# Attention over queries: values of four heads side by side in a column group, batches in row halves with a bank each, one output product per tile

## The chip, the cores and the metric

The kernel runs on one core of one Trainium2 chip. The metric is the device time of one execution in microseconds (us); lower is better. The engines named below are TensorE (PE in the profile; its weight loads are PEld), VectorE (DVE), ScalarE (ACT), GpSimd (POOL) and the queue that issues DMAs (SP).

## The reference

A transformer of four layers works on `x` of shape (64, 64, 128): 64 batches of 64 positions, 128 channels. Each layer adds a cross attention over a context and then a feed-forward part, both on the layer-normalised `x`. All numbers are float32. The change is in the attention of the third layer, which has 16 heads of 8 channels and whose softmax goes over the queries (`axis=1`), not over the keys:

```python
q = (queries @ Wq + bq).reshape(N, L, H, D)     # H = 16, D = 8
k = (keys @ Wk + bk).reshape(N, S, H, D)
v = (values @ Wv + bv).reshape(N, S, H, D)
sm = jnp.einsum('nlhd,nshd->nlhs', q, k) / math.sqrt(D)
sm = jax.nn.softmax(sm, axis=1)
attn = jnp.einsum('nlhs,nshd->nlhd', sm, v).reshape(N, L, H * D)
return attn @ Wo + bo
```

Since each key has a sum of its own over the queries, the kernel divides the value rows by that sum and leaves the exponentials as they are.

## The kernel before, in words

The stages run one after the other with a barrier between them: first attention and experts, second attention (`attn1`, over keys), an fp8 product, the third layer's attention (`attn2`), its experts, and a last attention with experts. `narrow_attention` writes both `attn1` and `attn2`; for `attn2` it is called with `over_keys=False`, and only those branches concern us. `x` is held as 32 tiles of 128 rows; a tile is two batches of 64 positions. Two tiles are a duo, and 16 duos go through a software pipeline that is unrolled in full: `body(s)` is called for each step s from 0 to 20 on every engine, and each engine runs its own instructions in that order. In step s, the duo numbers are s for the normalised input (x_back), p = s - 1 for the projections, b = s - 2 for scores, maxima, exponentials and values, c = s - 3 for the sums and the scaling of the values, a = s - 4 for heads and output product, and f = s - 5 for the add to `x`. Engines wait for each other by semaphores only.

TensorE's order within a step is what matters most: `scores(b)` (L1219, into banks 0 to 3), `project(p)` (L1290, L1291), `turn_top(b, 0)` (L1227, transposes the negated maxima of the first half), `attend_over_queries(a)` (L1340, the heads), `turn_top(b, 1)`, `lower(b, 0)` and `lower(b, 1)` (L1236, which add the negated maxima to the scores in the banks), `values(b)` (L1302), `outputs(a)` (L1281), `x_back(s)` (L1253). The next step's scores wait for the exponentials of this one (`exped`), because they use the same banks.

A float32 matmul shows in the trace as two records, each with a weight load of its own; a transpose (L1253) as one. A shape such as 128*32 stands for the rows and columns of the weights; matmuls whose weights lie in different parts of the array can run side by side.

- Heads before: in a tile t, the 16 heads are eight pairs f = 4 g + j. For each pair and each head x of it, the weights are 128 rows (the keys of both batches) by 32 columns of `v_bd`: 16 columns per batch, of which a head fills its own 8 and zeros the rest. The two heads accumulate in 32 rows of one bank. That is 2 x 2 x 2 x 4 = 32 matmuls a duo with 64 moving columns, all into bank 4.
- ScalarE copies that bank to `heads_t` (L1156, 128x256) between its copies of the transposed maxima (`take_top`, L1117, which comes from bank 5 for the first half and bank 7 for the second).
- Output product before: the rows of `heads_t` hold both batches, so the weights are masked per batch (`rows_w`, four multiplications on VectorE at the start, L976), and each tile takes two groups by two batches, eight matmuls a duo, into bank 7, columns 256 to 511. It waits for the add of the duo before (`added`).
- VectorE: `take_outputs(f)` (L1020, the add, and statistics L1091), `tops(b)` (L1013, two reductions of 128x1024), `sums(c)` (L1026, L1028, reciprocal L1032), `bias_values(b)` (L1049).
- GpSimd: `add_halves(c)` (L928), `base(a)` (L906), `spread_columns(p)` (L919), `scale_values(c)` (L940, two instructions, one per batch, that write a value times its reciprocal into `v_bd`).
- ScalarE: `x_t` (L1128), `normalise(s)` (L1110), `col_t` (L1145), `take_top(b, 0)`, `row_t` (L1150), `heads_t`, `take_top(b, 1)`, two exponentials (L1163).

## Time and profile before

| | us |
|---|---|
| median of 3 runs (1610.71 to 1612.11) | 1610.94 |
| the profiled execution | 1618.33 |
| its span | 1616.5 |
| TensorE busy (share of the span) | 1340.1 (83%) |
| VectorE busy | 1013.4 (63%) |
| ScalarE busy | 890.2 (55%) |
| GpSimd busy | 572.1 (35%) |
| heads, L1340: 1024 records | 18.8 |
| output product, L1281: 256 records | 18.4 |

The span is that of the instructions of one execution; the time around it is 1.8 us. Busy time is the time in which at least one instruction of the engine or group runs, so records that overlap count once. The median of the timed runs lies below the profiled execution.

### The profile page before, as it was taken

The numbers are of one execution on the slowest core, as the hardware profiler recorded it, in microseconds if no ns is written. First come the engines' busy times: TensorE is split into PE (matmuls) and PEld (weight loads), VectorE is DVE, ScalarE is ACT, GpSimd is POOL, SyncE is SP. The second block draws the span as 40 slices with busy tenths as digits, with TensorE's granted clock in tenths as the row PEclk, the third lists the DMA queues.
The fourth block names the chain that finished last, engine by engine and source line by source line (L and its number), as shares of the span: only waits on it lengthen the run. The fifth ranks groups of instructions, "written<-read, shape, count | busy, mean of one in ns | idle before, by whom it ended". The sixth has DMA issues, their size and how long they took to land. (4 is left out here: it accounts for less than half of the span.)

```text
span 1616.5 us, 43634 instructions
## 1 busy us (share of the span) xinstructions
PE 1340.1 (83%) x17135; PEld 1131.7 (70%) x17143; DVE 1013.4 (63%) x2679; ACT 890.2 (55%) x2064; POOL 572.1 (35%) x553
## 2 busy tenths in 40 slices
PE   6999999989999979963899669995187888768884
PEld 5888999867888958851455449994066666768783
DVE  7798997744433349978678674553386776533335
ACT  4666666534444549975566246662155555326663
POOL 3343343400000023415566136654523333344552
PEclk8999999999999989975999879997587777889997
DMA  6411100099950004300000102221101100012225
GB/s 188 177 32 29 37 19 3 2 144 185 154 70 1 1 19 130 117 2 0 28 19 12 54 19 67 70 64 56 41 26 31 31 28 22 25 46 73 71 64 173
DMA packets 148826, 94.14 MB, mean 58 GB/s; under 512 B 56240, under 2 KB 136624, under 8 KB 148112
## 3 DMA queue, kind: packets, MB, share of 16 engines
q1 hardware_dynamic: 139984, 73.51, 20.7%
q0 software_dynamic: 8640, 17.84, 3.6%
q8 instruction: 138, 2.26, 0.6%
q14 instruction: 64, 0.52, 0.1%
HBM read 51.32 MB, written 39.99 MB: 56 GB/s over the span
## 5 line engine op out<-in xcount | busy, mean ns | idle before, releaser
L1756 POOL DMA_INDIRECT moe_x_rows<-moe_rows,moe_source x71 | 87.7, 1235 | 92.0 <-DVE moe_source L1848 51.5
L2463 DVE TENSOR_TENSOR moe_hidden<-banks,moe_gate 128x256 f32<-128x256 f32 x103 | 43.1, 423 | 106.1 <-ACT moe_gate L2682 87.3
L439 POOL TENSOR_TENSOR wide_probs<-wide_probs,wide_key_mask 128x512 f32<-128x512 f32 x44 | 64.6, 1489 | 121.7 <-ACT wide_probs L623 121.7
L919 POOL TENSOR_TENSOR attn_col_bd<-attn_col_t,group_mask_sb 128x1024 f32<-128x1024 f32 x32 | 60.7, 1896 | 108.3 <-ACT attn_row_t L1150 108.3
L2271 POOL DMA_INDIRECT moe_results<-moe_y_rows,moe_until_blocks x71 | 68.9, 971 | 82.1 <-DVE moe_y_rows L2475 59.8
L889 POOL MEMSET attn_v_bd<- 128x576 f32 x2 | 1.2, 615 | 250.9 <-POOLq L168 250.9
L2076 POOL DMA_INDIRECT moe_rows<-moe_xhat,moe_slot x64 | 62.4, 974 | 74.6 <-DVE moe_slot L2399 55.9
L2682 ACT ACTIVATE moe_gate<-banks 128x256 f32<-128x256 f32 x103 | 39.8, 394 | 81.9 <-PE banks L2906 60.4
L2906 PE MATMUL banks<-moe_xb_t,moe_until_blocks 128*128 128x128 f32 x568 | 78.0, 281 | 0.5 <-issue 0.5
L2226 POOL DMA_INDIRECT moe_until_blocks<-moe_results,moe_slot x64 | 61.6, 962 | 43.5 <-POOLq L168 25.4
L3301 ACT ACTIVATE moe_router<-banks,moe_rb_sb 128x512 f32<-128x512 f32 x64 | 41.5, 689 | 63.1 <-PE banks L3434 45.4
L2906 PEld LDWEIGHTS banks<-moe_xb_t,moe_until_blocks 128*128 128x128 f32 x568 | 70.7, 196 | 0.8 <-issue 0.8
L600 ACT COPY wide_wv_sb<-banks 128x512 f32<-128x512 f32 x64 | 34.4, 590 | 54.4 <-PE banks L767 54.4
L730 PEld LDWEIGHTS banks<-wide_wo_sb,wide_wv_sb 128*128 128x128 f32 x512 | 61.7, 192 | 3.1 <-issue 0.9
L2675 ACT COPY moe_until_blocks<-moe_pack_sb 128x768 f32 x71 | 59.8, 843 | 6.7 <-issue 6.7
L730 PE MATMUL banks<-wide_wo_sb,wide_wv_sb 128*128 128x128 f32 x512 | 62.4, 275 | 0.7 <-ACT wide_wv_sb L600 0.7
L2918 PE MATMUL banks<-moe_until_blocks,moe_hidden 128*128 128x128 f32 x284 | 45.6, 284 | 19.3 <-DVE moe_y_rows L2475 19.3
L2867 PE MATMUL banks<-attn_v_bd,moe_until_back 128*64 128x18 f32 x1024 | 41.3, 220 | 24.0 <-issue 16.1
L2867 PEld LDWEIGHTS banks<-attn_v_bd,moe_until_back 128*64 128x64 f32 x1024 | 37.5, 147 | 32.1 <-issue 23.2
L2446 DVE TENSOR_REDUCE attn_top<-banks 128x8 f32<-128x512 f32 x64 | 43.3, 683 | 26.2 <-remote 13.8
L523 DVE TENSOR_REDUCE wide_top<-banks 128x8 f32<-128x512 f32 x64 | 41.1, 683 | 21.9 <-PE banks L695 21.9
L3429 PE MATMUL banks<-moe_router_high,joined_rw_high 128*128 128x512 f32 x128 | 52.7, 412 | 1.6 <-DVE moe_router_high L3242 1.4
(464 smaller groups left out, 4390.0 us busy)
## 6 DMA issues: line engine op xcount, KB each, us to landing
moe_rows<-route_empty_sb SPq DMA_DIRECT2D x8, 2624.0 KB, 22.0
attn_ctx<-in_ctx_t SPq DMA_DIRECT2D x48, 128.0 KB, 2.0
moe_until_blocks<-moe_rows SPq DMA_DIRECT2D x71, 66.0 KB
moe_pack_sb<-in_moe_pack SPq DMA_DIRECT2D x8, 578.0 KB, 4.0
moe_results<-moe_y_rows SPq DMA_DIRECT2D x71, 64.0 KB, 1.5
moe_w_sb<-in_moe_w SPq DMA_DIRECT2D x2, 2048.0 KB, 7.2
moe_until_back<-moe_results SPq DMA_DIRECT2D x16, 256.0 KB, 6.1
moe_pack_sb<-in_moe_pack SPq DMA_DIRECT2D x9, 384.0 KB, 4.6
```

The lines of the kernel that those rows point to most:

```text
L439: nc.gpsimd.tensor_tensor(some, some, keys, ALU.mult).then_inc(masked, 1)
L730: ins = nc.tensor.matmul(y_bank[:, t * P:(t + 1) * P], heads_t[:, 2 * t + f], w["wide_wo"][:, 2 * (d % GROUP) + f], start=(d % GROUP == 0 ...
L919: nc.gpsimd.tensor_tensor(col_bd[:], col_t[u.parity][:].unsqueeze(1).to_broadcast(shape), w["group_mask"][:].unsqueeze(2).to_broadcast(sha ...
L1756: nc.gpsimd.indirect_dma_start(x_rows[b % GATHERS][:], None, rows, bass.IndirectOffsetOnAxis(ap=source[:, b:b + 1], axis=0)).then_inc(gath ...
L2076: nc.gpsimd.indirect_dma_start(core.rows, bass.IndirectOffsetOnAxis(ap=self.slot[:, k, at:at + 1], axis=0), self.xhat[:, at], None).then_i ...
L2226: nc.gpsimd.indirect_dma_start(y_back[:, k, t], None, core.results2, bass.IndirectOffsetOnAxis(ap=core.slot2[:, k, t:t + 1], axis=0)).then ...
L2271: nc.gpsimd.indirect_dma_start(results, bass.IndirectOffsetOnAxis(ap=x_rows[b % LOADS][:, P:P + 1].bitcast(U32), axis=0), y_rows[b % GATHE ...
L2675: nc.scalar.copy(staged[b % STAGED][:], w["moe3_pack"][:, bass.ds(e, 1), :].rearrange("p a c -> p (a c)")).then_inc(staged_w, 1)
L2867: ins = nc.tensor.matmul(h_bank[half(b), at:at + 2 * (hd + 1)], probs_t[t][:, f, half(b)], v_bd[u % 2][:, t, b, f].rearrange("p h d -> p ( ...
L2906: ins = nc.tensor.matmul(hid_bank[m % DEEP][:, k * P:(k + 1) * P], weights[:, k * P:(k + 1) * P], rhs, start=True, stop=True)
L2918: ins = nc.tensor.matmul(y_bank[m % 2][:, 0:P], hidden[m % DEEP][:, f], weights[:, at:at + P], start=(f == 0), stop=(f == nf - 1))
L3429: nc.tensor.matmul(bank[:], rw2_high[:, f, at], router1_high[:, f], start=(f == 0), stop=False)
```

## The change

1. `v_bd` is laid out by tile t, column group j and head q of four. The weights of a head are now 64 rows (the keys of one batch) by 32 columns: four heads side by side with 8 columns each, of which the head fills its own and zeros the rest. The four heads of a group accumulate in 32 rows. Each batch has its own half of the rows and its own bank (4 and 7). That is 2 x 4 x 4 x 2 = 64 matmuls a duo with 64 moving columns.
2. So the rows of the heads are the 128 channels in order, and the columns are the positions of one batch. ScalarE copies two banks (128x128 each) into one `heads_t`, with both batches side by side.
3. The output product is one matmul of 128x128 for each tile with `Wo` as it is; the masked weights, their mask and the doubled rows of `Wo` go.
4. GpSimd scales the values of both batches in one instruction of 128 partitions; the semaphore `scaled` counts one for each duo.
5. Both halves of the transposed maxima go to bank 5, in different rows.
6. The wait for the add of the duo before moves from the output product to the heads, which now write to bank 7.

```diff
-            v_bd = [sb(f"v_bd{n}", [P, 2, PAIRS, 2, 2, 2, hd]) for n in range(2)]
+            v_bd = [sb(f"v_bd{n}", [P, 2, 4, 4, 4, hd]) for n in range(2)]
             heads_t = sb("heads_t", [P, 2, 2, SEQ])
-            rows_w = sb("rows_w", [P, 2, 2, P])
...
+        h_half = [core.bank[4], core.bank[7]]
-        top_bank = [core.bank[5], core.bank[7]]
+        top_bank = core.bank[5]
...
-                    for b in range(2):
-                        rows = slice(SEQ * b, SEQ * b + SEQ)
-                        if b == 1:
-                            pool.wait_ge(scaled, u.at(2, 1))
-                        own = v_bd[u.parity][rows].rearrange("p t f x b h d -> p (t f) (x b h) d")[:, :, 2 * b:2 * b + 6:5]
-                        nc.gpsimd.tensor_tensor(
-                            own, v_biased[u.parity][rows].rearrange("p t (f h d) -> p (t f) h d", h=2, d=hd),
-                            inverse[rows].rearrange("p (f h) -> p f h", h=2).unsqueeze(3)
-                            .to_broadcast([SEQ, 2 * PAIRS, 2, hd]), ALU.mult).then_inc(scaled, 1)
-                    pool.wait_ge(scaled, u.at(2, 2))
+                    own = v_bd[u.parity][:].rearrange("p t j q a d -> p (t j) (q a) d")[:, :, 0:16:5]
+                    nc.gpsimd.tensor_tensor(
+                        own, v_biased[u.parity][:].rearrange("p t (j q d) -> p (t j) q d", q=4, d=hd),
+                        inverse[:].rearrange("p (n q) -> p n q", q=4).unsqueeze(3).to_broadcast([P, 8, 4, hd]), ALU.mult
+                    ).then_inc(scaled, 1)
+                    pool.wait_ge(scaled, u.at(1, 1))
...
-                    nc.vector.memset(top[:], 0.0)
-                    for g in range(2):
-                        for b in range(2):
-                            ins = nc.vector.tensor_scalar(rows_w[:, g, b], w[name + "_wo"][:, g],
-                                                          w["block_mask"][:, b:b + 1], None, ALU.mult)
-                    ins.then_inc(weighted, 1)
+                    nc.vector.memset(top[:], 0.0).then_inc(weighted, 1)
...
-                        nc.scalar.copy(heads_t[:].rearrange("p t g q -> p (t g q)"), h_bank[:, 0:4 * SEQ]).then_inc(ht_taken, 1)
+                        for b2 in range(2):
+                            ins = nc.scalar.copy(heads_t[:, :, b2], h_half[b2][:, 0:P].rearrange("p (t q) -> p t q", t=2))
+                        ins.then_inc(ht_taken, 1)
...
                         if u.past(1):
                             pe.wait_ge(added, u.at(1, 0))
                         for t in range(2):
-                            for g in range(2):
-                                for b in range(2):
-                                    ins = nc.tensor.matmul(y_bank[half(b), 256 + t * P:256 + (t + 1) * P],
-                                                           heads_t[:, t, g], rows_w[:, g, b], start=(g == 0), stop=(g == 1))
+                            ins = nc.tensor.matmul(y_of(t), heads_t[:, t].rearrange("p b q -> p (b q)"), w[name + "_wo"][:],
+                                                   start=True, stop=True)
...
-                    pe.wait_ge(scaled, u.at(2, 2))
+                    pe.wait_ge(scaled, u.at(1, 1))
                     if u.past(1):
                         pe.wait_ge(ht_taken, u.at(1, 0))
+                        pe.wait_ge(added, u.at(1, 0))
                     for t in range(2):
-                        for g in range(2):
-                            for x in range(2):
-                                for j in range(4):
-                                    f = 4 * g + j
+                        for q in range(4):
+                            for j in range(4):
+                                for b in range(2):
                                     ins = nc.tensor.matmul(
-                                        h_bank[32 * j:32 * j + 32, (2 * t + g) * SEQ:(2 * t + g + 1) * SEQ],
-                                        v_bd[u.parity][:, t, f, x].rearrange("p b h d -> p (b h d)"),
-                                        probs[u.parity][:, t, 2 * f + x], start=(x == 0), stop=(x == 1))
+                                        h_half[b][32 * j:32 * j + 32, t * SEQ:(t + 1) * SEQ],
+                                        v_bd[u.parity][half(b), t, j, q].rearrange("p a d -> p (a d)"),
+                                        probs[u.parity][half(b), t, 4 * j + q], start=(q == 0), stop=(q == 3))
                     ins.then_inc(headed, 1)
...
```

## Rows read from the trace of the kernel before

**Rows 1.** Busy time by stretch, steady part: us, busy and (instructions) of each engine, clock.

```profile
core 0: us, PE busy (x) PEld busy (x) DVE busy (x) ACT busy (x) POOL busy (x), PEclk, DMA share, GB/s
...
830.00:890.00 60.00, 57.39 (x1150) 35.49 (x1144) 48.85 (x87) 37.02 (x76) 39.70 (x40) 1.00 0.05 14
```

**Rows 2.** Order in time, one step: start us, length us, engine, line, operation, shapes, count.

```profile
836.73 1.12 PE L1219 MATMUL banks<-attn_col_bd,attn_row_t 32*64 32x256 f32 x32
...
837.95 2.36 DVE L1013 TENSOR_REDUCE attn_top<-banks 128x16 f32<-128x1024 f32 x2 [0.53 <-PE banks L1219]
...
839.23 0.30 PE L1227 MATMUL banks<-ident_sb,attn_top 128*32 128x128 f32 x2 [0.33 <-DVE attn_top L1013]
...
839.44 1.10 PE L1340 MATMUL banks<-attn_probs,attn_v_bd 128*32 128x64 f32 x62
...
840.36 0.41 PE L1227 MATMUL banks<-ident_sb,attn_top 128*32 128x128 f32 x4
...
840.62 0.37 ACT L1156 COPY attn_heads_t<-banks 128x256 f32<-128x256 f32 x1 [0.29 <-PE banks L1340]
...
840.70 1.71 PE L1236 MATMUL banks<-row_pick_sb,attn_top_t 32*64 32x512 f32 x16
...
841.02 0.26 ACT L1117 COPY attn_top_t<-banks 64x128 f32<-64x128 f32 x1
...
841.92 1.94 ACT L1163 ACTIVATE attn_probs<-banks 128x1024 f32<-128x1024 f32 x2 [0.64 <-PE banks L1236]
...
842.35 0.71 PE L1302 MATMUL banks<-attn_wv_sb,attn_ctx 128*128 128x128 f32 x4
...
842.99 1.09 PE L1281 MATMUL banks<-attn_rows_w,attn_heads_t 128*64 128x128 f32 x16
...
843.10 0.42 DVE L1049 TENSOR_TENSOR attn_v_biased<-banks,attn_bv_sb 128x256 f32<-128x256 f32 x1 [0.68 <-PE banks L1302]
...
844.01 0.44 PE L1253 MATMUL banks<-ident_sb,attn_xhat 128*128 128x128 f32 x2
...
844.13 0.42 DVE L1020 TENSOR_TENSOR x<-banks,attn_based 128x256 f32<-128x256 f32 x1 [0.61 <-PE banks L1281]
...
844.38 1.12 PE L1219 MATMUL banks<-attn_col_bd,attn_row_t 32*64 32x256 f32 x32
```

**Rows 3.** One group of instructions: count, busy us, mean ns of one, idle before.

```profile
L1340 PE MATMUL banks<-attn_probs,attn_v_bd 128*32 128x64 f32 x1024 | 18.8, 220 | 1.9 <-POOL attn_v_bd L940 1.9
```

**Rows 4.** Order in time, a step without heads and output product.

```profile
776.38 1.12 PE L1219 MATMUL banks<-attn_col_bd,attn_row_t 32*64 32x256 f32 x32 [0.71 <-POOL attn_col_bd L919]
...
781.51 1.94 ACT L1163 ACTIVATE attn_probs<-banks 128x1024 f32<-128x1024 f32 x2 [0.78 <-PE banks L1236]
...
783.60 0.69 PE L1219 MATMUL banks<-attn_col_bd,attn_row_t 32*64 32x256 f32 x16
```

**Rows 5.** Busy time of L1219 on PE: stretch, us, busy (running), clock, DMA.

```profile
836.72:836.74 0.02, 0.01 (x3) 1.00 1.06 359
836.74:836.76 0.02, 0.02 (x6) 1.00 0.29 102
836.76:836.78 0.02, 0.02 (x8) 1.00 1.18 410
```

**Rows 6.** Order in time, the end of the stage.

```profile
897.34 0.42 DVE L1020 TENSOR_TENSOR x<-banks,attn_based 128x256 f32<-128x256 f32 x1 [0.55 <-PE banks L1281]
...
900.47 1.33 POOL L940 TENSOR_TENSOR attn_v_bd<-attn_v_biased,attn_inverse 64x256 f32<-64x256 f32 x2 [1.28 <-DVE attn_inverse L1032]
...
901.85 1.10 PE L1340 MATMUL banks<-attn_probs,attn_v_bd 128*32 128x64 f32 x64 [1.94 <-POOL attn_v_bd L940]
...
903.44 1.97 PE L1281 MATMUL banks<-attn_rows_w,attn_heads_t 128*64 128x128 f32 x16 [0.49 <-ACT attn_heads_t L1156]
...
905.46 0.42 DVE L1020 TENSOR_TENSOR x<-banks,attn_based 128x256 f32<-128x256 f32 x1 [4.28 <-PE banks L1281]
```

**Rows 7.** Order in time, the start of the stage: weight loads.

```profile
771.35 0.20 PEld L1253 LDWEIGHTS banks<-ident_sb,attn_xhat 128*128 128x128 f32 x2 [0.58 <-DVE attn_rows_w L976]
```

More of the change, by code:

```diff
@@ L53 @@
     "wide_later": [("wide_wo", [P, 8, P], F32)],
-    "const": [("group_mask", [P, 4], F32), ("block_mask", [P, 2], F32), ("row_pick", [P, 512], F32)],
+    "const": [("group_mask", [P, 4], F32), ("row_pick", [P, 512], F32)],
     "mask_i": [("mask_i_rows", [P, TILES, SEQ], I32), ("batch_rows", [P, P], F32)],
@@ L61 @@
     "attn2": [("attn2_wq", [P, P], F32), ("attn2_wk", [P, P], F32), ("attn2_wv", [P, P], F32),
-              ("attn2_wo", [P, 2, P], F32), ("attn2_bq", [P, 1], F32), ("attn2_bk", [P, 1], F32),
+              ("attn2_wo", [P, P], F32), ("attn2_bq", [P, 1], F32), ("attn2_bk", [P, 1], F32),
               ("attn2_bv", [P, P], F32), ("attn2_bo", [P, P], F32)],
@@ L857, in narrow_attention @@
         p_bank = core.bank[6]
-        h_bank = core.bank[7] if over_keys else core.bank[4]
+        h_bank = core.bank[7] if over_keys else None
+        h_half = [core.bank[4], core.bank[7]]
         y_bank = core.bank[7]
-        top_bank = [core.bank[5], core.bank[7]]
+        top_bank = core.bank[5]
         y_of = lambda t: y_bank[:, 256 + t * P:256 + (t + 1) * P]
@@ L1030, in sums @@
                     if c.past(1):
-                        dve.wait_ge(scaled, c.at(2, 0))
+                        dve.wait_ge(scaled, c.at(1, 0))
                     nc.vector.reciprocal(inverse[:], total[:]).then_inc(inverted, 1)
@@ L1047, in bias_values @@
                     if b.past(2):
-                        dve.wait_ge(scaled, b.at(2, -2))
+                        dve.wait_ge(scaled, b.at(1, -1))
                     nc.vector.tensor_tensor(
@@ L1116, in take_top @@
                     act.wait_ge(top_turned, b.at(2, 1 + n))
-                    nc.scalar.copy(top_t[rows], top_bank[n][rows, 0:P]).then_inc(top_taken, 1)
+                    nc.scalar.copy(top_t[rows], top_bank[rows, 0:P]).then_inc(top_taken, 1)
                 def body(s):
@@ L1226, in turn_top @@
                     for j in range(2 * n, 2 * n + 2):
-                        ins = nc.tensor.matmul(top_bank[n][32 * j:32 * j + 32, 0:P], top[:, n], w["ident"][:],
+                        ins = nc.tensor.matmul(top_bank[32 * j:32 * j + 32, 0:P], top[:, n], w["ident"][:],
                                                start=True, stop=True)
@@ L3505, in by_query @@
     return np.broadcast_to(rows, (2, SEQ, TILES, SEQ)).reshape(P, TILES, SEQ)
-def twice_rows(weights):
-    rows = weights.reshape(2, 4, 1, 16, -1).transpose(1, 2, 3, 0, 4)
-    return np.broadcast_to(rows, (4, 2, 16, 2, rows.shape[-1])).reshape(P, 2, -1)
 def by_group(weights):
@@ L3576 @@
     laid["wide_wo"] = a["L0_xattn_Wo"].reshape(8, P, D).transpose(1, 0, 2)
-    heads, halves, batches = np.arange(P) // 8, np.arange(P) // SEQ, np.arange(P) // 16 % 2
+    heads, halves = np.arange(P) // 8, np.arange(P) // SEQ
     laid["group_mask"] = (heads[:, None] % 4 == np.arange(4)).astype(np.float32)
-    laid["block_mask"] = (batches[:, None] == np.arange(2)).astype(np.float32)
     group_row = 8 * (np.arange(P) // 32 % 2) - np.arange(P) % 32
@@ L3594 @@
         laid[f"attn{n}_wq"], laid[f"attn{n}_wk"], laid[f"attn{n}_wv"] = wq, wk, wv
-    laid["attn2_wo"], laid["attn3_wo"] = twice_rows(a["L2_xattn_Wo"]), a["L3_xattn_o_w"].T
+    laid["attn2_wo"], laid["attn3_wo"] = a["L2_xattn_Wo"], a["L3_xattn_o_w"].T
     column = lambda v: v.reshape(-1, P).T
```

## The prediction

> **What bounds the kernel now.** I read the page first: the span is 1616.5 us, and TensorE is the busiest engine (83%), but no engine fills the span, so the change has to be priced in the stage that it touches. That stage, the second attention, lies between 768 and 907 us. Next came the busy time by stretch over its steady part [rows 1]: TensorE is busy 57.39 of 60.00 us at a granted clock of 1.00 (2.4 GHz), VectorE 48.85, ScalarE 37.02, GpSimd 39.70. TensorE alone looks like the bound, but its line counts overlapping passes, so I went on to the order in time [rows 2]. The reader is to see a loop in it that repeats every 7.65 us (scores at 836.73, the next scores at 844.38), one duo of two tiles each time. I call the start of the scores S and the start of the second pair of transposed maxima T (840.36).
>
> From S to T (3.63 us) VectorE decides: the scores end at 837.85, its two reductions run from 837.95 to 840.31, and T follows 0.05 later. The heads (L1340, values times exponentials) sit in that wait: they begin in earnest at 839.44, and their last record starts at 840.54 - 0.22 = 840.32 (the mean of their records is 220 ns [rows 3]). So they are free today, with nothing to spare. From T to the next S (4.02 us) two chains run side by side. One is subtraction on TensorE (L1236), then the exponentials on ScalarE, 841.92 to 843.86; the scores may overwrite the banks after that. The other is TensorE's own order: L1236, values (L1302), output product (L1281, to 844.08), transposes (L1253), scores. The second ends last: 0.52 us lie between the end of the exponentials and the scores. Where a step has neither heads nor output product [rows 4], scores follow 0.15 us after the exponentials (783.45 to 783.60), and the step takes 783.60 - 776.38 = 7.22 us.
>
> **The change, part by part.**
>
> *Output product.* Eight matmuls of 128x64 weights (16 records, 1.09 us) become two of 128x128 (4 records). In that shape two records take 0.44 (L1253) and four 0.71 (the values), so each further one 0.135. The four new records follow the values in the same shape, without a break: 842.35 + 0.71 + 4 x 0.135 = 843.60, where they ended at 844.08. The transposes behind them also wait for the biased values on VectorE, 843.10 to 843.52 [rows 2]. They would start at 843.57 (within one shape the next records begin before the last ones end), last the same 0.44, and the next shape begins 0.07 before their end, as now (844.45 and 844.38): 843.94. The exponentials allow 843.86 + 0.15 = 844.01. The later one counts: 844.01 against 844.38, a gain of 0.37 us a step. The exponentials are what is late next, and no further gain is to be had there.
>
> *Heads.* 32 matmuls with 128 rows become 64 with 64 rows: 64 records become 128, on eight tiles (two row halves by four column groups) where there were four. Passes per tile stay at 16. First, the shape: now L1227 and L1340 have the same one (128x32), and heads start 0.2 us before the maxima end; where the shape changes, the next starts only 0.07 us before the end (840.36 + 0.41 = 840.77 against 840.70, and four more such pairs in [rows 2]). The maxima end at 839.23 + 0.41 = 839.64, so heads start at 839.57. Then the pace: 62 records on four tiles are 15.5 rounds in 840.32 - 839.44 = 0.88 us, 0.057 a round. Eight tiles appear in the scores (32x64): matmuls start there at three per 0.02 us until eight run [rows 5], 0.0067 each, which eight times over is 0.053, just under a round. So I take 0.057 x 15 + 0.05 for the eight starts + 0.02 for the first load = 0.93: the last starts at 840.50 and ends at 840.72, and the second maxima (another shape again) start at 840.65. T is late by D = 0.29 us. From both sides: D cannot be below zero, as VectorE's 840.31 stays; and if 128 records keep the pace of the 64 (0.88 / 62 = 0.014 each, 1.80 us together), the last starts at 841.37, T comes at 841.52, and D = 1.16. I take 0.29, since the rows with eight tiles show the faster start, and keep both ends: a long run of short matmuls on eight tiles stands in no row.
>
> The Trainium skill, page "TensorEngine Tiling (Array Packing)", section "Instruction Overhead", speaks against this part: each matmul has some 60 cycles of overhead, so that no tiling should be taken from a dimension that is already small. By that, 64 matmuls at 60 cycles of the 2.4 GHz (25 ns) would be 1.6 us, an estimate near the upper end above. The starts in [rows 5], eight in about 0.05 us, lie far below 25 ns each, so the trace does not agree where the tiles differ.
>
> *The copy of the heads* becomes two of 128x128 from two banks: 2 x 0.26 (the price of the 64x128 copy L1117) for 0.37, so 0.15 more. ScalarE takes the maxima (L1117, 841.02) behind it, and the second half of L1236 waits for that. But the heads now end after the first shape change at T + 0.07 instead of T + 0.18, so copies start at T + 0.15 and end at T + 0.68 against T + 0.63 now: L1236 ends 0.05 later, which the slack between 843.94 and 844.01 takes.
>
> *Waits and banks.* The wait for the add (L1020) moves from the output product to the heads. In the step shown the add runs at 844.13, so the one before it at 836.48 to 836.90, over 2 us ahead of the heads: nothing. If that cover went, the maxima and everything behind them on TensorE would queue. Both maxima now share a bank in different rows: nothing.
>
> *GpSimd's scaling* becomes one instruction for two (1.33 us for both, [rows 6]), about 0.67 less. In the loop nothing waits for it (GpSimd is idle a third of the time), so it counts at the end only.
>
> *The end of the stage* [rows 6]. The last chain: add 897.34, sums, reciprocal, scaling 900.47, heads 901.85, copy, output product 903.44 (1.97 us for what takes 1.09 in the loop), add 905.46. Here nothing is hidden. The output product before the first add ends 844.08 - 843.60 = 0.48 earlier. Scaling: -0.66. Heads: 0.93 + 0.22 = 1.15 for 1.10, +0.05. Copies +0.15. Last output product: four records, 0.71 x 1.97 / 1.09 = 1.28 for 1.97: -0.69. Together -1.65, and the D of the step before comes on top.
>
> *The start.* Four multiplications that build the masked weights go; TensorE waited for them for up to 0.58 us [rows 7], mostly beside warming matmuls: -0.1. A 64 KB smaller load and one load less, long before use: nothing.
>
> **The sum.** Steps 4 to 15 have heads, output product and transposes: 12 x (0.29 - 0.37) = -1.0. Step 16 has no transposes ahead of the scores, so I count D without gain: +0.3. End: -1.65 + 0.3 = -1.35. Start: -0.1. Total -2.2 us (in general 12 x (D - 0.37) + D for step 16, D - 1.65 at the end, with the heads of the end longer as D grows: about 15 D - 6.5). The profiled execution took 1618.33 us (span 1616.5 and 1.8 around it), so 1616.1; it lies 0.46% above the median of the runs, 1610.94, and the same 2.2 us off that is 1608.7.
>
> **Rivals.**
> 1. *The second shape change and the number of starts decide (slower).* Heads grow to 1.80 us, between VectorE's reduction and the second maxima, where nothing covers them: D = 1.16, 15 x 1.16 - 6.5 = +10.9, 1621.8. It turns to a loss from D = 0.43, that is heads longer than about 1.1 us from first to last start. For it: twice the records, and 0.053 against 0.057 leaves no room. Against it: [rows 5]. The Trainium skill's rule above ("TensorEngine Tiling (Array Packing)", "Instruction Overhead") would land in this rival too, at an estimated D of 0.96 and +7.9.
> 2. *The shape change costs less than I think* (row halves of the same column groups go on without a break). D = 0.13 (839.44 in place of 839.57 for the start of the heads; the same at their end counts as a margin): -4.5, 1606.4. Against it: all the pairs in [rows 2] with a new shape show 0.07. With D = 0 the floor is 1604.4.
> 3. *The copies are late.* Two copies at 0.37 each as the long one: the second half of L1236 starts 0.22 later, values and transposes with it, and the gain of a step falls from 0.37 to 0.22: 12 x 0.15 = 1.8, so -0.4, 1610.5. Against it: the 64x128 copy takes 0.26.
>
> **How the numbers follow.** Forecast 0.50, rival 1 0.20, rival 2 0.15, rival 3 0.15. About 0.2% (3.2 us) is what a measurement of this kernel can tell from no change: below 1607.7 is faster, above 1614.2 slower. The forecast is 1.0 us from the lower bound, and its own range (D from 0.20 to 0.42, and half a microsecond either way for the ends of the stage) is 1607.0 to 1611.0, so a part of 0.15 of its 0.50 counts as faster; with rival 2 that is 0.30. Rival 1 and a little of rival 3 give slower 0.22. Same: 0.48. The range goes from just above the floor, 1604.5, into rival 1: 1617.
>
> **What would show it.** In the changed profile: the heads with 128 records from 0.9 to 1.0 us between first and last start (right) or near 1.8 (rival 1); an overlap of only about 0.07 with the maxima on both sides of them; T 3.9 us after S; scores 0.15 us behind the exponentials, the step 7.57 us; output product of four records before 843.6 in the step's own time; scaling as one row of about 0.67; about 1.4 us less from the last exponentials to the last add. The mechanism is wrong if the step is under 7.45 or over 7.75 us.

## The result, and the profile after

The changed kernel takes 1630.17 us (median of 8 runs, 1623.31 to 1634.39), the kernel before, on the same chip, 1610.83 (10 runs, 1607.03 to 1613.87). The ratio is 1.0121, with a 95% interval of 1.0102 to 1.0140: slower by about 19 us, where the forecast was 1608.7 and the top of its range 1617. The profiled execution took 1632.05 us, with a span of 1630.1.

The loss is in the stage itself. From its first scores to its last add it takes 129.5 us before (776.38 to 905.89) and 148.1 after (773.18 to 921.30). That stage time is the measure from here on: everything behind the stage took between 690.6 and 711.9 us in the profiled executions of this study, with the same code in it, so whole times blur a few microseconds.

First a step in which nothing goes wrong, in order of time (start, length, engine, line, operation). It answers to [rows 2]; scores are L1212, maxima L1220, heads L1331, subtraction L1229, values L1293, output product L1272, transposes L1246:

```profile
787.61 1.12 PE L1212 MATMUL banks<-attn_col_bd,attn_row_t 32*64 32x256 f32 x32
...
788.82 2.36 DVE L1004 TENSOR_REDUCE attn_top<-banks 128x16 f32<-128x1024 f32 x2 [1.59 <-PE banks L1212]
...
790.10 0.41 PE L1220 MATMUL banks<-ident_sb,attn_top 128*32 128x128 f32 x4 [0.31 <-DVE attn_top L1004]
...
790.45 1.48 PE L1331 MATMUL banks<-attn_probs,attn_v_bd 64*32 64x64 f32 x128
...
791.86 0.41 PE L1220 MATMUL banks<-ident_sb,attn_top 128*32 128x128 f32 x4
791.97 0.43 ACT L1148 COPY attn_heads_t<-banks 128x128 f32<-128x128 f32 x2 [0.77 <-PE banks L1331]
...
793.36 0.65 POOL L936 TENSOR_TENSOR attn_v_bd<-attn_v_biased,attn_inverse 128x256 f32<-128x256 f32 x1 [0.20 <-DVE attn_inverse L1023]
793.42 1.94 ACT L1156 ACTIVATE attn_probs<-banks 128x1024 f32<-128x1024 f32 x2 [0.73 <-PE banks L1229]
...
794.30 0.61 PE L1272 MATMUL banks<-attn_wo_sb,attn_heads_t 128*128 128x128 f32 x4
...
795.50 0.48 PE L1212 MATMUL banks<-attn_col_bd,attn_row_t 32*64 32x256 f32 x8
```

The exponentials end at 793.42 + 1.94 = 795.36 and the next scores start 0.14 later: the gain at the output product is there. But the heads take 1.48 us, and the two maxima are 791.86 - 790.10 = 1.76 apart where [rows 2] have 840.36 - 839.23 = 1.13. So D = 0.63, and the clean step is 795.50 - 787.61 = 7.89 for 7.65. That is +0.24 us a step. The last of the 13 steps has no transposes and took 7.29 us before, so there it is 7.89 - 7.29 = 0.60: together 12 x 0.24 + 0.60 = 3.5. It does not make 18.6.

The rest is in steps that are not clean. The worst three take 11.91, 11.84 and 10.09 us. In order of time, PE alone, the first of these:

```profile
829.12 1.12 PE L1212 MATMUL banks<-attn_col_bd,attn_row_t 32*64 32x256 f32 x32
...
831.96 1.37 PE L1331 MATMUL banks<-attn_probs,attn_v_bd 64*32 64x64 f32 x114
835.40 0.36 PE L1331 MATMUL banks<-attn_probs,attn_v_bd 64*32 64x64 f32 x14 [2.07 <-issue]
835.69 0.64 PE L1220 MATMUL banks<-ident_sb,attn_top 128*32 128x128 f32 x4
836.26 2.41 PE L1229 MATMUL banks<-row_pick_sb,attn_top_t 32*64 32x512 f32 x16
...
839.62 1.06 PE L1272 MATMUL banks<-attn_wo_sb,attn_heads_t 128*128 128x128 f32 x4
```

TensorE stops after 114 of 128 records, in the middle of a run of matmuls none of which waits for a semaphore, and goes on 2.29 us after the start of the last record before. The reader is to look at "issue": it means that the profile shows nothing that the engine waited for. Behind it everything is slow: the output product takes 1.06 for 0.61. The waits of PE over the stage (engine, line, what for: total us, times, longest) say how often:

```profile
PE banks L1331 <- issue: 5.9, 4, 2.1
...
PE banks L1220 <- issue: 1.4, 1, 1.4
PE banks L1331 <- DVE x L1011: 1.2, 2, 0.6
```

With the last record's own start as the beginning, five standstills of over 1 us lie in the 13 full steps: 1.63 us at 816.10, 2.29 at 833.11, 2.14 at 853.58, 1.10 at 883.03 and 1.98 at 899.56, together 9.1 us. Now count TensorE's instructions in the trace in order of time: weight loads, matmuls and its waits for semaphores, of which a step has five. All five standstills fall on the same count modulo 256 (without the waits they don't). In a stretch just before the heads go on at 835.40, the DMA queues carry one thing:

```profile
q8 instruction: 1, 0.02, 5.8%
```

It is one packet of 16,384 bytes, from 832.80 to 833.95: 64 bytes for each of 256 instructions, the next block of code. The other four standstills have such a packet too, and TensorE goes on 2.3 to 2.6 us after its start. The page's own row of that queue is `q8 instruction: 145, 2.38, 0.6%`, where before there were 138 packets; over the whole execution TensorE has 37,127 such instructions, 145 times 256, and before 35,463, 138.5 times. Busy time by stretch (us, busy and count of each engine, granted clock, DMA share) shows what follows:

```profile
832.80:833.95 1.15, 0.53 (x50) 0.37 (x39) 1.15 (x2) 0.00 (x0) 1.15 (x1) 1.00 0.06 14
833.95:835.40 1.45, 0.00 (x0) 0.00 (x0) 0.81 (x2) 0.00 (x0) 1.25 (x2) 1.00 0.00 0
835.40:841.03 5.63, 5.63 (x44) 3.07 (x43) 0.74 (x2) 2.63 (x5) 0.70 (x2) 0.52 0.03 7
```

After the standstill the granted clock is 0.52, about the lower of the two levels (1.2 GHz), to the end of the step; for [rows 1] it was 1.00. This step and the next take 11.91 + 8.57 = 20.48 us for 2 x 7.89: 4.70 more, of which 2.29 is the standstill and the rest the low clock. After 1.63 and 1.10 us the clock stays at 1.00; after 1.98 us it is 0.78 over the rest of the step. Over 13 full steps the stage's loop goes from 99.14 to 118.02 us, +18.9: 3.5 from D against the gain, 9.1 standing still, and 6.3 more, of which 4.9 lie at the low clock in the steps of the two standstills of over 2 us and the steps behind them.

**Theory A (instruction supply).** The new heads need 256 instructions a step where there were 128. TensorE can't have them faster than it gets them: this sets the pace of a burst (D), and where a whole 16 KB block is used up within some 3.7 us, the next is not there yet (the standstills). **Rival B (the form).** Eight tiles of 64 rows, two changes of shape a step, own banks and moved waits are slow by themselves, and the clock falls with them.

The Trainium skill, page "Advanced Engine Details and Errata", section "ISA Cache", has 16 KB cache lines of 256 instructions; the spacing of the standstills agrees. What a line that comes late costs, the rows above tell: 1.1 to 2.3 us, and the clock after it.

### The profile page after: what moved, and what is told of

It is laid out like the page before. It is cut to its first block and busy times, and to the rows that moved or that the text cites. A ratio compares the mean times of both kernels' runs of the same rounds, so it can differ in the third digit from the quotient of the medians.

```text
span 1630.1 us, 45293 instructions
## 1 busy us (share of the span) xinstructions
PE 1350.0 (83%) x17967; PEld 1136.9 (70%) x17975; DVE 1004.3 (62%) x2675; ACT 889.7 (55%) x2080; POOL 559.2 (34%) x537
## 3 DMA queue, kind: packets, MB, share of 16 engines
q8 instruction: 145, 2.38, 0.6%
## 5 line engine op out<-in xcount | busy, mean ns | idle before, releaser
L2858 PE MATMUL banks<-attn_v_bd,moe_until_back 128*64 128x18 f32 x1024 | 44.6, 227 | 22.6 <-issue 17.2
L2909 PEld LDWEIGHTS banks<-moe_until_blocks,moe_hidden 128*128 128x128 f32 x284 | 38.9, 199 | 23.6 <-DVE moe_hidden L2454 23.4
```

Of the source, the lines that this page charges most:

```text
L2858: ins = nc.tensor.matmul(h_bank[half(b), at:at + 2 * (hd + 1)], probs_t[t][:, f, half(b)], v_bd[u % 2][:, t, b, f].rearrange("p h d -> p ( ...
L2909: ins = nc.tensor.matmul(y_bank[m % 2][:, 0:P], hidden[m % DEEP][:, f], weights[:, at:at + P], start=(f == 0), stop=(f == nf - 1))
```

## The experiments

Times of the stage and the loop, from the traces (a standstill here is a gap of over 0.65 us between starts on TensorE without a semaphore, counted in the 13 full steps; the ratio is of whole times against the kernel before on the same chip):

```
kernel                           stage us  clean step  standstills  ratio (95%)
before                            129.5      7.65          0        1
changed                           148.1      7.89          5        1.0121 (1.0102 to 1.0140)
half the heads                    122.5      7.27          0        0.9987 (0.9956 to 1.0018)
output product alone              124.3      7.27          0        0.9962 (0.9935 to 0.9990)
narrow columns                    148.9      7.78          5        1.0151 (1.0119 to 1.0184)
boundaries 128 earlier            161.9      7.89          7        1.0188 (1.0164 to 1.0212)
before + 32 short, in a row       156.5      9.50          0        1.0161 (1.0141 to 1.0182)
heads split                       129.8      7.67          0        1.0037 (1.0017 to 1.0056)
placed, 385 a step                138.4      7.91          1        1.0140 (1.0123 to 1.0157)
split and placed                  131.9      7.69          1        1.0021 (1.0000 to 1.0042)
placed badly, 385 a step          160.1      7.91          6        1.0208 (1.0191 to 1.0225)
placed, 384 a step                138.8      7.91          0        1.0046 (1.0028 to 1.0063)
before + 32 short, in turn        143.7      8.17          3        1.0061 (1.0033 to 1.0089)
```

### Half the heads

```diff
-                        for q in range(4):
+                        for q in range(0, 4, 3):
```

> The changed kernel with two of the four value slots of each column group (32 of 64 matmuls, 64 of 128 records a step; half of each head group's product is left out). Theory A (instruction supply): after the first 64 instructions of a burst TensorE gets a new one only every 5 ns, and where 256 in program order are used up in less than about 3.2 us it stands still until the next 16 KB packet of instructions has landed. Then the 64 records take 0.5 to 0.6 us from first to last start, the second transposed maxima come on time, a step is 7.25 to 7.30 us, no standstill of over 0.6 us is left, and with D = 0 the time is 15 x 0 - 6.5 below before: 1604, 1602.5 to 1607. Rival B (the form: eight 64-row tiles and two shape changes cost by themselves, and the low clock comes with them): standstills and low clock stay in some steps, 1610 to 1622.

The step, PE alone:

```profile
791.40 1.12 PE L1212 MATMUL banks<-attn_col_bd,attn_row_t 32*64 32x256 f32 x32
...
794.24 0.86 PE L1331 MATMUL banks<-attn_probs,attn_v_bd 64*32 64x64 f32 x64
795.02 0.41 PE L1220 MATMUL banks<-ident_sb,attn_top 128*32 128x128 f32 x4
```

Every step takes 7.27 us, no standstill is left, and the stage is 7.0 us shorter than before, about the 6.5 of the formula. The whole time fell less surely (0.9987, an interval from -0.4 to +0.2%). The form is all there: tiles, shapes, banks, waits. So Rival B's fixed costs are out, but half the work is missing as well, and the pace is no better than 10 ns a record: 0.86 - 0.22 = 0.64 us for 64, where 0.5 to 0.6 was expected.

### The output product alone, in the kernel before

```diff
-                            for g in range(2):
-                                for b in range(2):
-                                    ins = nc.tensor.matmul(y_bank[half(b), 256 + t * P:256 + (t + 1) * P],
-                                                           heads_t[:, t, g], rows_w[:, g, b], start=(g == 0), stop=(g == 1))
+                            ins = nc.tensor.matmul(y_of(t), heads_t[:, t].rearrange("p g q -> p (g q)"), rows_w[:, t, 0],
+                                                   start=True, stop=True)
```

> The kernel before with only its output product changed: two matmuls of 128x128 for eight of 128x64 (the two column halves go in as they are and one weight matrix each is used, so the sum over the batch mask is left out). Both theories: the gain alone. Scores 0.15 us behind the exponentials, step 7.25 to 7.30 us, heads 1.10 us as before, no standstill; 12 x 0.37 + 0.5 + 0.7 = 5.6 us less, 1605.2 (1603.5 to 1607). If the form of the output product were itself what is slow in the changed kernel: 1611 or more.

All 13 steps take 7.27 or 7.28 us, and the stage is 5.2 us shorter. In order of time, the heads' main group and the output product, which takes 0.61 us as in the changed kernel:

```profile
789.09 1.06 PE L1338 MATMUL banks<-attn_probs,attn_v_bd 128*32 128x64 f32 x60
...
792.51 0.61 PE L1279 MATMUL banks<-attn_rows_w,attn_heads_t 128*128 128x128 f32 x4
```

So this half of the change is worth what the prediction said, and the loss is in the heads alone.

### The same heads with a third of the columns

```diff
+                                    wide = SEQ if q == 0 else 8
                                     ins = nc.tensor.matmul(
-                                        h_half[b][32 * j:32 * j + 32, t * SEQ:(t + 1) * SEQ],
+                                        h_half[b][32 * j:32 * j + 32, t * SEQ:t * SEQ + wide],
...
-                                        probs[u.parity][half(b), t, 4 * j + q], start=(q == 0), stop=(q == 3))
+                                        probs[u.parity][half(b), t, 4 * j + q, 0:wide], start=(q == 0), stop=(q == 3))
```

> The changed kernel with 8 of 64 columns in three of the four matmuls of each head group and batch (the other 56 columns of those products are left out): the same instructions in the same order on the same tiles and banks, a third of the columns (22 of 64 on average). Theory A (supply): the columns don't matter; 128 records take 1.2 to 1.4 us, D 0.55 to 0.65, standstills of 1 to 2.5 us in the same steps (4, 6, 8, 11, 13, with one step either way missing or new), and the time is that of the changed kernel, 1624 to 1634. Rival B (the passes on eight tiles decide the pace): 8 rounds of 64 columns and 8 x 3 / 4 of 8 leave under 0.6 us for the heads, D near zero, 1604 to 1609.

```profile
791.72 1.37 PE L1332 MATMUL banks<-attn_probs,attn_v_bd 64*32 64x64 f32 x128
793.02 0.41 PE L1220 MATMUL banks<-ident_sb,attn_top 128*32 128x128 f32 x4
```

Two thirds of the columns gone take the heads from 1.48 to 1.37 us and the step from 7.89 to 7.78, no more. The standstills are in the same five steps (4, 6, 8, 11, 13) for 1.07 to 2.76 us. This is the run that decides between A and B on the pace: it goes by instructions, not by what the tiles have to pass.

### The boundaries moved by 128 instructions

```diff
                 keep_warm(core, s_bank[3], 10)
                 if not over_keys:
+                    for n in range(32):
+                        j = 32 * (n % 4)
+                        nc.tensor.matmul(s_bank[n % 4][j:j + 32, 0:8], w["ident"][:, j:j + 32], w["ident"][:, 0:8],
+                                         start=True, stop=True)
                     pe.wait_ge(weighted, 1)
```

> The changed kernel with 32 tiny matmuls more (128 instructions) ahead of the stage's first step. Theory A (supply): the 16 KB boundaries move by 128 instructions, so other steps are hit. In the changed kernel standstills of over 1 us are in steps 4, 6, 8, 11 and 13 (step 1 the first with scores, heads and output product, S at 787.6); now steps 3, 5, 7 and 12, doubtful 9 or 10, none in 4, 6, 8, 11, 13; each at the same instruction number modulo 256 as before the shift. Time near the changed kernel's, 1620 to 1634. Rival B (form or clock): the standstills stay in the steps where they are.

The first of the standstills in order of time, now in step 2:

```profile
797.85 1.07 PE L1335 MATMUL banks<-attn_probs,attn_v_bd 64*32 64x64 f32 x84
800.88 0.68 PE L1335 MATMUL banks<-attn_probs,attn_v_bd 64*32 64x64 f32 x44 [1.96 <-issue]
```

Steps 2, 5, 7, 9 and 12 stand still for 2.0 to 2.7 us, none of the former five does; expected were 3, 5, 7 and 12, with 9 or 10 doubtful. The one in step 2 was not expected; in step 3 only a smaller one is left (0.56 us idle, across a wait for a semaphore, so not in the table). Steps 7 and 10 have gaps of 0.67 and 0.73 us besides, the first of them not at a boundary, but at the low clock behind the standstill. Nothing in a step's own work has changed: where the block ends decides which steps are hit. That the stage became 13.7 us longer, not about the same, was not expected: the five add up to 11.7 us for 9.1, a sixth lies in the tail, and the low clock follows each.

### Short matmuls in the kernel before

```diff
                                         probs[u.parity][:, t, 2 * f + x], start=(x == 0), stop=(x == 1))
+                                    for y in range(2 * x):
+                                        ins = nc.tensor.matmul(
+                                            h_bank[32 * j:32 * j + 32, (4 + y) * SEQ:(4 + y) * SEQ + 8],
+                                            v_bd[u.parity][:, t, f, y].rearrange("p b h d -> p (b h d)"),
+                                            probs[u.parity][:, t, 2 * f + y, 0:8], start=True, stop=True)
```

> The kernel before, with nothing of the change, and 32 matmuls of 8 columns more in the heads of each step, in their own shape, into unused columns: 256 instructions in the heads' burst for 128, some 425 a step, and hardly any columns more. Theory A (supply): the heads grow from 1.06 to about 1.5 us, the second maxima come 0.4 us late or more, and three to six of 13 steps have a standstill of over 1 us at one instruction number modulo 256, low clock behind it; 10 to 28 us above before (0.6 to 1.8%). Rival B (64-row tiles, the second change of shape, own banks and moved waits of the changed kernel are what costs): none of these is here, no standstill, at most 3 us above before.

The steps take 9.50 us and none stands still. Three matmuls in a row now go to one column group, and the 64 further records cost 1.85 us a step, 29 ns each. So this run tells nothing of the pace in turn; but it is a first sign that the number of instructions is not enough for a standstill: its fastest blocks last 3.3 to 3.4 us, and the next packet starts 0.5 to 1.1 us behind the boundary. The next version goes round the four column groups:

```diff
+                            for y in range(2):
+                                for j in range(4):
+                                    ins = nc.tensor.matmul(
+                                        h_bank[32 * j:32 * j + 32, (4 + y) * SEQ:(4 + y) * SEQ + 8],
+                                        v_bd[u.parity][:, t, 4 * g + j, y].rearrange("p b h d -> p (b h d)"),
+                                        probs[u.parity][:, t, 2 * (4 * g + j) + y, 0:8], start=True, stop=True)
```

> The kernel before with the same 32 matmuls of 8 columns more a step, now in turn over the four column groups (in the run before this one each column group got three in a row, which cost 30 ns a record and kept the blocks slow). Theory A (supply): the 64 further records come at about 10 ns each, the heads grow by 0.6 to 0.8 us, a step without standstill is 7.9 to 8.3 us, and three to six of 13 steps have a standstill of over 0.8 us at one instruction number modulo 256; the stage (129.5 us from its first scores to its last add in the kernel before) takes 140 to 160 us. Rival B (64-row tiles, own banks, moved waits): no standstill, stage at most 133 us.

```profile
PE banks L1227 <- DVE attn_top L1013: 6.3, 17, 0.7
PE banks L1236 <- issue: 2.4, 3, 0.8
```

A clean step is 8.17 us, and steps 2, 5 and 8 have standstills of 1.3 to 1.4 us between starts, all at one count modulo 256. The stage takes 143.7 us. This kernel has no tile of 64 rows, none of the new banks and no moved wait: 128 instructions more in the burst are enough for both parts of the loss. Rival B falls.

### Heads split, boundaries placed

*Split*: the heads of the first tile go ahead of the first maxima.

```diff
+                    if a.inside(DUOS) and not over_keys:
+                        attend_over_queries(a, 0)
                     if b.inside(DUOS) and not over_keys:
                         turn_top(b, 0)
                     if a.inside(DUOS) and not over_keys:
-                        attend_over_queries(a)
+                        attend_over_queries(a, 1)
```

> The changed kernel with the heads of the first tile moved ahead of the first transposed maxima, those of the second left behind them: the same instructions, 32 matmuls here and 32 there. Theory A (pace and blocks): the idle 0.31 us ahead of the maxima takes a part and both bursts are half as long, so D falls from 0.63 to 0.1 or less and a clean step is 7.27 to 7.37 us; but 256 instructions still pass in under 3.2 us, so standstills of over 1 us stay in 4 to 6 of 13 steps and the time lies 5 to 9 us under the changed kernel's on the same chip, still 8 to 16 above before. Rival B (one burst that runs dry is all there is): with bursts of half the length the standstills go, and the time is 2 to 5 us under before.

```profile
788.47 0.86 PE L1332 MATMUL banks<-attn_probs,attn_v_bd 64*32 64x64 f32 x64
789.26 0.41 PE L1220 MATMUL banks<-ident_sb,attn_top 128*32 128x128 f32 x4
789.60 0.86 PE L1332 MATMUL banks<-attn_probs,attn_v_bd 64*32 64x64 f32 x64
790.39 0.41 PE L1220 MATMUL banks<-ident_sb,attn_top 128*32 128x128 f32 x4
```

Both expectations missed in part. The long standstills are gone, against A's number for them: the longest steps take 8.0 to 8.1 us. But a clean step is 7.67, not 7.27 to 7.37: from the scores at 786.36 to the second maxima at 790.39 TensorE has no gap at all now, 4.03 us, since each half takes its own 0.8. The stage is back at 129.8 us, no better than before. The whole time lies some 5 us above before all the same (1.0037); where they go, the trace of the stage does not show.

*Placed*: the subtraction of the maxima becomes half as many instructions, and short matmuls ahead of the stage put the boundaries near instruction 126 and 382 of one step (385 in all) and 253 of the next.

```diff
-                    for b in range(2):
-                        for j in range(2 * n, 2 * n + 2):
-                            r = slice(32 * j, 32 * j + 32)
-                            ins = nc.tensor.matmul(s_bank[j][half(b), :], top_t[r, half(b)], w["row_pick"][r, :],
-                                                   start=False, stop=True, skip_group_check=True)
+                    for j in range(2 * n, 2 * n + 2):
+                        r = slice(32 * j, 32 * j + 32)
+                        ins = nc.tensor.matmul(s_bank[j][:, :], top_t[r, :], w["row_pick"][r, :],
+                                               start=False, stop=True, skip_group_check=True)
...
+                    for n in range(43):
+                        j = 32 * (n % 4)
+                        nc.tensor.matmul(s_bank[n % 4][j:j + 32, 0:8], w["ident"][:, j:j + 32], w["ident"][:, 0:8],
+                                         start=True, stop=True)
```

> The changed kernel with the subtraction of the maxima as four 32x128 matmuls instead of eight 32x64 (16 instructions less, so a step has 385 instructions, one and a half blocks of 256) and 43 tiny matmuls (172 instructions) ahead of the stage, so that the block boundaries fall near instructions 126 and 382 of one step and 253 of the next, outside the stretch from the scores to the first third of the heads. Theory A (blocks): no standstill of over 0.5 us in any step and the granted clock at 1.00 from the second full step to the last; every step 7.8 to 7.95 us (D stays 0.63); the time is that of the sum for D = 0.63 without standstills, 15 x 0.63 - 6.5 = +3 against before (0 to +6). Rival B (a long burst stops at times wherever the boundary is): standstills in 4 to 6 steps, +12 to +20.

> The changed kernel with both: heads split around the first transposed maxima, and the boundaries placed as in the kernel with 43 tiny matmuls. Theory A: no standstill, steps 7.27 to 7.37 us, D near zero: 15 x 0.05 - 6.5, that is 4 to 6.5 us under before, about 0.996 to 0.9975. Rival B: standstills stay, the time is 3 us or more above before.

> The same kernel as the one with 43 tiny matmuls and the 32x128 subtraction, but with 67 of them: the boundaries lie 96 instructions earlier, near 30 of every second step, where 256 instructions pass in 3.2 to 3.6 us. Theory A (blocks): a standstill of 1 to 2.5 us in each second full step (six or seven of 13), low clock behind each, 15 to 28 us above before. Rival B (no matter where the boundary lies): the same as with 43, within 2 us.

The third has 67 for 43, the boundaries 96 instructions earlier. Its busy time by stretch, from step 2 on, one line a step:

```profile
790.75:798.66 7.91, 7.44 (x191) 4.74 (x191) 6.04 (x13) 4.89 (x12) 4.50 (x5) 1.00 0.07 19
798.66:810.36 11.70, 9.49 (x191) 6.05 (x191) 5.70 (x11) 4.88 (x11) 5.24 (x5) 0.79 0.05 16
810.36:819.16 8.80, 8.30 (x191) 4.95 (x191) 5.93 (x11) 4.88 (x11) 3.73 (x5) 0.90 0.05 15
819.16:831.08 11.92, 9.48 (x191) 6.01 (x191) 5.60 (x9) 4.88 (x11) 5.10 (x5) 0.78 0.06 15
831.08:839.77 8.69, 8.18 (x192) 4.96 (x191) 5.94 (x11) 4.89 (x12) 3.85 (x5) 0.91 0.05 16
```

Every second step stands still for 2.1 to 2.3 us and loses its clock; the waits of PE sum up to

```profile
PE banks L1335 <- issue: 11.8, 6, 2.1
```

and in the well placed one to

```profile
PE banks L1335 <- issue: 1.9, 1, 1.9
```

This one has a single standstill of 2.15 us, in step 2 of its profiled execution (1610.8 us), but its other runs took 1616.7 to 1623.5. So the whole time missed its expectation clearly: 1.0140, some 22 us above before, for 0 to 6. What differed in those runs no trace shows. Its split sister came to 1.0021, the forecast 0.996 to 0.9975 having counted on a D that the split does not give, and two standstills of 0.84 and 0.60 us were left. The last of the series takes one wait out of each step, so that the boundaries stop drifting:

```diff
                     if u.past(1):
-                        pe.wait_ge(ht_taken, u.at(1, 0))
                         pe.wait_ge(added, u.at(1, 0))
```

> The kernel with the 32x128 subtraction and tiny matmuls ahead of the stage, with one wait less a step (the heads' wait for their own earlier copy, which the output product ahead of them has waited for): 384 instructions a step, so that the boundaries stay at the same places, near 118 and 374 of one step and 246 of the next (45 tiny matmuls). Theory A (blocks): no standstill of over 0.5 us, all steps 7.85 to 7.95 us, clock 1.00 throughout, and the time 0 to 6 us above before in every round, with less spread than the changed kernel. If the boundary is still hit in some runs (the earlier kernel of this kind took 1610.8 in its profiled run, but 1616.7 to 1623.5 in the others): 10 us or more above before, and what a boundary costs then depends on more than its place.

The same stretches, steps 2 to 5:

```profile
796.92:804.83 7.91, 7.44 (x190) 4.74 (x191) 5.99 (x13) 4.88 (x12) 4.50 (x5) 1.00 0.08 20
804.83:812.74 7.91, 7.42 (x190) 4.74 (x191) 5.75 (x12) 4.88 (x11) 4.47 (x5) 1.00 0.06 20
812.74:820.80 8.06, 7.59 (x191) 4.87 (x191) 5.79 (x10) 4.88 (x11) 4.49 (x5) 1.00 0.07 20
820.80:828.72 7.92, 7.45 (x191) 4.75 (x191) 5.77 (x10) 4.89 (x12) 4.48 (x5) 1.00 0.06 19
```

In all 13 steps the clock is 1.00 and none takes over 8.06 us: 103.14 us for the loop, where the badly placed one took 129.71 with the same matmuls in the same order and one wait more a step. The two kernels with 385 a step differ in nothing but the 43 or 67 short matmuls ahead of the stage, and their loops took 106.07 and 129.71 us. So 23.6 us hang on where the blocks end and on nothing else, and 26.6 where the drift goes too. (Over all runs the whole times of those two are closer: 1621.4 and 1633.4.) The packets tell how. Where the boundary lies in the scores, as in the badly placed kernel, the next block's packet starts only 3.4 us later, when the heads have begun (802.30 for a boundary at 798.94); where it lies in the heads, as here, after 0.8 us (792.73 for 791.96). What is left against the 99.14 us of before, 4.0 us, is nearly all D: 12 x 0.26 + 0.62 = 3.7. The whole time missed the expectation (1.0046, about 7 us, for 0 to 6): the drift-free place holds for full steps only, and in the next step, the first without scores behind it, stands a gap:

```profile
894.98 1.05 PE L1334 MATMUL banks<-attn_probs,attn_v_bd 64*32 64x64 f32 x83
898.28 0.82 PE L1334 MATMUL banks<-attn_probs,attn_v_bd 64*32 64x64 f32 x45 [2.24 <-issue]
```

No kernel that computes the whole reference came out ahead of the one before.

## Why the prediction was wrong

- *Output product: right.* 0.37 a step was forecast from the values' row and the exponentials; alone it gives 7.65 - 7.27 = 0.38, and scores 0.14 us behind the exponentials in the changed kernel.
- *Shape changes: right.* Heads start 0.06 before the maxima end (790.45 for 790.10 + 0.41) and the second maxima 0.07 before the heads end (791.86 for 790.45 + 1.48).
- *Pace of the heads: the term that failed.* "Then the pace: ... Eight tiles appear in the scores (32x64): matmuls start there at three per 0.02 us until eight run, 0.0067 each" took the first eight starts of [rows 5] for a run of 128. In the changed kernel, too, the first 32 records (64 instructions with their loads) of a burst start within 0.24 us; the other 96 then take 1.03, about 11 ns each. First to last start is 1.48 - 0.22 = 1.26 for 0.93, and D 0.63 for 0.29. The measured value lies between the two bounds of the text (0 and 1.16). The formula makes +3.0 us of it, and the placed kernel's loop shows +4.0: slower, but by a fifth of the loss.
- *What no step counted: the larger miss.* The 15.4 us of standstills and low clock have no term in the sum; the prediction put them at nothing without a reason. The text asked how fast eight tiles can pass columns, and how fast a matmul can start; it did not ask where 256 instructions in 1.5 us come from. The bounds "from both sides" were bounds of the array alone.
- *Rival 1* had the side and the reason ("the number of starts"), at 1621.8, but its price was a pace of 14 ns in every step alike. The clean step is better than that (7.89 for 8.4), the hit ones far worse. The Trainium skill's 60 cycles a matmul ("TensorEngine Tiling (Array Packing)", "Instruction Overhead"), at 25 ns for each of the 64, gave an estimate of 1.6 us; the trace has 20 ns each (1.26 us for 64) over the whole run and 15 in its first 32 records, so it lies below the page's figure in both.
- *Rival 3, copies: no.* Two take 0.43 us together for 0.52.
- *Waits: one miss.* In the loop the moved wait for the add costs nothing, as said. At the end, where no scores stand between, the heads wait for it twice, 0.6 us each: `PE banks L1331 <- DVE x L1011: 1.2, 2, 0.6`.
- *Scaling: right.* 0.65 us as one row for 0.67 (and 1.33 of [rows 6]).
- *End: right in total, by luck in part.* From the end of the last exponentials to the last add before took 8.81 us (897.07 to 905.88), after 7.11 (914.19 to 921.30): 1.70 less, for 1.4 to 1.65. But from the last heads to their copy it took 1.92 us for 1.16 (a gap of 0.4 at a block boundary is in it), where 0.05 more was forecast, and from the last output product to the add 0.75 for 2.02, where 0.69 less was forecast. The two misses nearly cancel.
- *Start: open.* 0.1 us can't be read: the parts ahead of the stage already differ by 3.2 us between the two executions.
- "The mechanism is wrong if the step is ... over 7.75 us": it is 7.89 where clean, so by its own test the sum fell.

What stays open: first, what sets the 10 ns a record in a long burst. It goes by the count and not by the columns, but whether the instructions come no faster or each costs TensorE a fixed time, no run separates; Theory A's word "supply" is shown for the standstills, not for D. Second, what starts the packet. In the changed kernel it comes 0.8 to 1.5 us behind most boundaries, but 2.4 to 4.3 behind others. Both kinds of block stood still: the early packet where 256 instructions would have passed in 1.5 us (814.57 to 817.73), the late one where they would have taken 3.5 (829.66 to 835.40). Yet the placed kernel passed blocks in 3.3 us and the split one in 2.3 with gaps under 0.45. So that place and rate decide is shown; a rule that gives each gap beforehand was not found.

## What to carry to other kernels

Before cutting matmuls into more and shorter ones, count instructions, not columns: PE, PEld and the waits together, over the densest stretch of a step. Where 256 of them would pass within some 4 us, expect TensorE to stop for the next block now and then, and to lose its clock for a step. (In the steps of the loop, the blocks ahead of a standstill of over 1 us had taken 1.4 to 4.1 us; others passed in 3.3 us without one.) A change that looks neutral in the clean step can cost its whole loss in the hit ones, so look at the longest steps first, and at "issue" on a line that has no semaphore.

## What the runs showed of the hardware

- In the loop of each kernel the standstills of over 1 us fell on one count of instructions modulo 256, waits included, and were 1.1 to 2.8 us long. In the changed kernel TensorE went on 2.3 to 2.6 us after the start of a 16,384 byte packet on the queue named "instruction", which itself takes about 1 us.
- In a burst, the first 64 instructions started 3.7 ns apart or less, the following ones 5 to 6 ns apart, whether a matmul had 64 columns or 8; three matmuls in a row to one column group cost 29 ns for each record added.
- Behind the standstills of 2.29 and 2.14 us the granted clock was 0.52 and 0.53 up to the end of the step (5.6 and 5.7 us); behind that of 1.98 us it was 0.78 (4.1 us); behind those of 1.63 and 1.10 us it stayed at 1.00.
- 24 short matmuls more or less ahead of the stage moved the loop by 23.6 us, and with one wait less a step by 26.6: a kernel's time can hang on where its code falls.
